# Features of an adder convolution read through a row pattern and written without gaps

### What does this kernel compute?

```python
# x: (8, 32, 512, 512) float32, weight: (32, 32, 3, 3)
x = x + blur5x5(gn(x))                      # layer 0, reflect padding

qx, qw = quantise(gn(x)), quantise(weight)  # layer 1, values -127 to 127
patches = ...                               # 3x3, padding 1
q_out = -sum(abs(patch - w), axis=(c, kh, kw))
x = x + q_out * INPUT_SCALE
```

### What does the change do?

The source of a feature is now a pattern of 16 rows of 512 values, 514 apart, that starts at the tap's row and column. The feature is written as 8192 values without gaps, the slots are that much shorter, and a matmul reads its row at a multiple of 512 in place of `row * 514 + kw`.

```diff
-        feat_d = sb("feat_d", [P, D_SLOTS, FEAT], BF16)
-        feat_a = sb("feat_a", [P, A_SLOTS, FEAT], BF16)
+        feat_d = sb("feat_d", [P, D_SLOTS, ROWS * W], BF16)
+        feat_a = sb("feat_a", [P, A_SLOTS, ROWS * W], BF16)
...
+        def taken(source, tap):
+
+            kh, kw = tap // 3, tap % 3
+            return xt[:, bass.ds(source + kh * QP, FEAT)].rearrange("p (r c) -> p r c", c=QP)[:, :, kw:kw + W]
+
+        def feature(feat, slot):
+            return feat[:, slot, :].rearrange("p (r c) -> p r c", c=W)
...
-                        nc.scalar.activation(feat_a[:, slot, :], xt[:, bass.ds(source + (tap // 3) * QP, FEAT)], ACT.Relu,
+                        nc.scalar.activation(feature(feat_a, slot), taken(source, tap), ACT.Relu,
...
-                        nc.vector.tensor_scalar(feat_d[:, slot, :], xt[:, bass.ds(source + (tap // 3) * QP, FEAT)],
+                        nc.vector.tensor_scalar(feature(feat_d, slot), taken(source, tap),
...
             def sum_feature(u, tap, f, slot, feat, free):
-                kw = tap % 3
...
-                            at = ((SETS * j + s) * RPB + r) * QP + kw
+                            at = ((SETS * j + s) * RPB + r) * W
```

### What did one profiled run look like?

One profiled execution on the slowest core, in us unless ns is written; L12 is line 12 of the kernel. 1 busy time (PEld: TensorE's weight loads), 2 busy tenths in 40 slices (PEclk: granted clock), 3 DMA queues, 4 the chain that ended last, 5 costly groups with the idle time before them and its releaser, 6 DMA issues.

```text
span 34056.6 us, 746125 instructions
## 1 busy us (share of the span) xinstructions
PE 27532.6 (81%) x320300; PEld 9864.3 (29%) x320300; DVE 33094.0 (97%) x15360; ACT 32528.9 (96%) x7474; POOL 9621.6 (28%) x1677
## 2 busy tenths in 40 slices
PE   7888888888888888888888888888888888766666
PEld 2232222322222322223222223222222232222222
DVE  4999999999999999999999999999999999999999
ACT  4999999999999999999999999999999999999999
POOL 1221124343311242433433432214332344200000
PEclk7999999999999999999999999999999999999999
DMA  3211111111111111111111111111111111111110
GB/s 114 55 43 40 45 46 40 42 44 44 43 40 49 43 40 45 46 40 43 42 46 43 40 46 45 40 43 46 42 43 42 46 43 40 42 24 21 24 24 17
DMA packets 707013, 1449.32 MB, mean 43 GB/s; under 512 B 152852, under 2 KB 284436, under 8 KB 695376
## 3 DMA queue, kind: packets, MB, share of 16 engines
q1 hardware_dynamic: 703568, 1398.62, 16.2%
HBM read 694.31 MB, written 672.14 MB: 40 GB/s over the span
## 4 chain that ended last, share of the span: by engine, by line
DVE 42%; issue 38%; PE 12%; ACT 6%; POOL 1%; DVEq 0%; ACTq 0%; POOLq 0%; SPq 0%; DMA 0%; PEld 0%
DVE feat_d L787 41%; PE sums L916 7%; ACT feat_a L607 5%; PE blurred L843 2%; PE blurred L847 1%; POOL spread L477 1%; ACT q_int L538 1%; PE sums L927 1%; PE blurred L870 0%; POOL coef L477 0%; PE blurred L862 0%; PE blurred L866 0%; ACT q_int L533 0%; POOL xin L464 0%; DVE q_int L706 0%
## 5 line engine op out<-in xcount | busy, mean ns | idle before, releaser
L787 DVE TENSOR_SCALAR feat_d<-xt,qw 128x8224 bf16 x14291 | 32543.4, 2357 | 425.4 <-PE sums L916 421.5
L607 ACT ACTIVATE feat_a<-xt,neg_qw 128x8224 bf16 (+1 forms) x4141 | 29361.2, 7155 | 691.4 <-PE sums L916 682.3
L916 PE MATMUL sums<-feat_d,sel 128*32 128x512 bf16 x228656 | 15550.4, 400 | 4436.1 <-DVE feat_d L787 4312.9
L916 PEld LDWEIGHTS sums<-feat_d,sel 128*32 128x32 bf16 x228656 | 5419.4, 100 | 15278.4 <-DVE feat_d L787 9131.5
L464 POOL COPY xin<-xin 128x8 f32<-128x8 f32 x516 | 7112.6, 13831 | 3252.9 <-DMA xin<-x 3252.9
L916 PE MATMUL sums<-feat_a,sel 128*32 128x512 bf16 x66256 | 4791.0, 413 | 1480.6 <-ACT feat_a L607 1477.6
L477 POOL TENSOR_TENSOR spread<-x_stats,moment 128x1 f32<-128x1 f32 x257 | 532.5, 2072 | 15074.9 <-DVE moment L689 10052.9
L843 PE MATMUL blurred<-xin,kept 128*128 128x512 f32 x7040 | 4000.5, 650 | 0.0
L916 PEld LDWEIGHTS sums<-feat_a,sel 128*32 128x32 bf16 x66256 | 1668.8, 102 | 4462.2 <-ACT feat_a L607 2105.5
L843 PEld LDWEIGHTS blurred<-xin,kept 128*128 128x128 f32 x7040 | 1073.8, 190 | 1543.9 <-issue 1523.6
L477 POOL TENSOR_TENSOR coef<-moment,neg_half 128x1 f32<-128x1 f32 x257 | 901.4, 3508 | 1456.4 <-DVE moment L695 773.4
(11 more groups left out here) (78 smaller groups left out, 4629.7 us busy)
## 6 DMA issues: line engine op xcount, KB each, us to landing
xin<-x SPq DMA_DIRECT2D x130, 2048.0 KB, 9.5
x_scratch<-xin SPq DMA_DIRECT2D x128, 2048.0 KB, 7.6
res<-x_scratch SPq DMA_DIRECT2D x4096, 64.0 KB, 2.1
out<-res SPq DMA_DIRECT2D x4096, 64.0 KB, 1.9
xt<-q_scratch SPq DMA_DIRECT2D x256, 578.2 KB, 9.5
q_scratch<-q_int SPq DMA_DIRECT2D x256, 514.0 KB, 9.2
halo<-xin SPq DMA_DIRECT2D x2390, 12.0 KB
feat_a<-xin SPq DMA_DIRECT2D x180, 12.0 KB
```

What stands on the lines that cost most here:

```text
L607: nc.scalar.activation(feat_a[:, slot, :], xt[:, bass.ds(source + (tap // 3) * QP, FEAT)], ACT.Relu, bias=neg_qw[:, (u * FU + f) * TAPS + ...
L787: nc.vector.tensor_scalar(feat_d[:, slot, :], xt[:, bass.ds(source + (tap // 3) * QP, FEAT)], qw[:, (u * FU + f) * TAPS + tap:(u * FU + f) ...
L916: ins = nc.tensor.matmul(sums[32 * j:32 * j + 32, u % 2, r * W:(r + 1) * W], sel[:, s * (FU + 1) + f, :], feat[:, slot, at:at + W], start= ...
```

### What were the times without the change?

| what | value |
|---|---|
| time, median of three | 34082.57 us |
| time of the profiled execution | 34058.4 us |
| its span | 34056.6 us |
| DVE busy | 33094.0 us (97%) |
| ACT busy | 32528.9 us (96%) |
| PE busy, matmuls | 27532.6 us (81%) |
| granted TensorE clock, mean | 0.941 |
| DMA engines, mean over the span | 43 GB/s |

### What happened to the run time?

New time over old: 0.9952, so close to no change.

The changed kernel took 33917.46 us, the median of five runs (33907.23 to 33924.32), against 34082.57 us before (five runs, 34041.45 to 34112.83): the ratio is 0.9952, 95% interval 0.9938 to 0.9966, so 165 us or 0.5% faster. Run again beside other runs of the kernel before it took 33947.61 us against 34095.46 us, 148 us less, with the same ratio and interval.

What follows compares the result with a forecast made beforehand. The prediction took VectorE to bound the kernel, with ScalarE nearly as full. Nearly all of VectorE's 119 us saving gave 34,083 - 115 = 33,968 us, forecast as 33,970 us, range 33,890 to 34,090 us.

Steps and rivals of the forecast that it cites:

- VectorE bounds the kernel: In the steady stretch VectorE is busy 25,623 of 26,000 us (98.5%), so its feature cost makes the time.
- a VectorE feature falls by 8.3 ns: VectorE's features: 32 fewer values at 0.261 ns each, to about 2349 ns; 14,291 features save 119 us.
- The row that was to show rows free of charge: VectorE instruction on 4096 values in 8 rows of 512, 1221 ns; gave 0.261 ns a value, no row price.
- a fixed part of 214 ns: VectorE feature of 2357 ns: what is left after 2143 ns for 8224 values at the streaming rate.
- a ScalarE feature falls by 27 ns: ScalarE's features: 0.832 ns a value, so 4141 features save 110 us.
- neither maker keeps the other waiting for longer: VectorE and ScalarE features shrink by the same third of a per cent, so the tables' fixed order stays balanced.
- TensorE's reads are no limit: TensorE's matmuls of features read the same 512 columns each; TensorE is busy 21,639 of 26,000 us.
- The sum of 115 us: Whole kernel: 34,083 - 115 = 33,968 us, the saving nearly all VectorE's.
- The term for VectorE: VectorE's saving on its 14,291 features, 119 us.
- the forecast of 33,970 us: Predicted time of the whole changed kernel, with 33,890 to 34,090 us as the range.
- The way to a slower kernel: Middle column's odd bf16 starts halve VectorE's rate: a third of its features take 4482 ns, adding some 10.2 ms.

### Why was the prediction right in direction and off in its parts?

The main cause of the 148 to 165 us: each feature has 32 values fewer, and VectorE, which is busy for 97% of the span, starts its 14,291 features 5.7 ns closer together. That is 81 us of VectorE's own time, about half of the gain. The other half is shorter waits of VectorE for a free slot, and it is known less well. With only VectorE's features changed the kernel was 97 us faster, with only ScalarE's 23 us, with both makers changed and TensorE's reads left as they were 112 us, and with TensorE's reads at multiples of 512 alone 41 us.

A large part of these waits hangs on something that the change doesn't touch, as the traces show. GpSimd (POOL) makes a term of the variance of the next group of channels, and TensorE, which takes its matmuls in order, stands idle when that comes late; the last section shows the rows of one such case. In the kernel before, 198 of the 425 us of VectorE's waits came within 20 us after one of 45 such waits of TensorE of over 2.5 us, though these stretches of 20 us fill under 3% of the span. After the change it was 162 of 361 us and 46 waits, in a second profile of the same kernel 203 of 403 us and 57 waits, and with the reads alone 143 of 395 us and 33 waits. All other waits of VectorE fell from 227 us to 199 and 200 us in the two profiles of the change. So two terms are alike in both profiles of the change: 76 to 81 us of VectorE's busy time and 27 to 28 us of these other waits. What is left moves with how often GpSimd is late, and that differs between two executions of one kernel.

- That VectorE bounds the kernel held. Its busy time and its waits before features account for 145 of the 151 us between the first two profiled spans.
- That a VectorE feature falls by 8.3 ns, 119 us in all, because a row pattern has no price of its own, was mis-sized. Thirty-two values are indeed worth 8.4 ns between starts: that is what a kernel gained whose features are one run of 8192 values, without rows. The 16 rows give back 2.7 ns, so 5.7 ns and 81 us are left. The row that was to show rows free of charge (4096 values in 8 rows, 1221 ns) gives a duration, and the working left a fixed part of 214 ns for the feature where the instruction on a single value took 154 ns. With 60 ns between them, a difference of 2.7 ns can't show there.
- That a ScalarE feature falls by 27 ns was near: 25 ns with ScalarE's form alone or with the old reads (7153 to 7128 ns). In the whole change it falls by 36 ns. ScalarE's shortening alone took 99 us off its busy time on features and was worth 23 us of the kernel's time, with an interval that reaches zero.
- That neither maker keeps the other waiting for longer put VectorE's waits at no change. They fell by 64 us in the first profile of the change and by 22 us in the second.
- That TensorE's reads are no limit and count for nothing did not hold as it stood. With only the reads moved, to columns that are not the tap's, the kernel was 41 us faster, with TensorE itself busy for 80% of the span. VectorE's busy time stayed; ScalarE's features got 11 ns shorter, 39 us of its busy time. In that profile VectorE waited 55 us less behind late results of GpSimd and 24 us more elsewhere, so whether the addresses paid or the shifted timing is open.
- The sum of 115 us, taken almost wholly from VectorE, came out 33 to 50 us short. The term for VectorE was 38 us too large, while the shorter waits were missing. These two errors partly cancel, so it is partly luck that the forecast of 33,970 us lies within 22 to 53 us of the two measurements.
- The way to a slower kernel, VectorE at half its rate on rows that start on an odd value, did not come about: in the first profile of the change all 14,291 features lie between 2330 and 2401 ns, and about a third of them start there. The Trainium skill, in "Vector Engine (DVE) Microarchitecture Reference", section 5.1, says that 4-byte alignment makes no difference to the choice of VectorE's faster modes; the trace agrees, by that narrow spread.

What stays open is how TensorE's reads slow ScalarE. The Trainium skill, in "SBUF — State Buffer", section "Who interferes with whom", holds that TensorE and ScalarE never wait for anyone there. Here the same ScalarE instruction had a median of 7153 ns with reads at `row * 514 + kw` and 7142 ns with reads at `row * 512`, and the new form 7128 and 7117 ns; the measurement decides, and ScalarE's time goes with TensorE's reads by some 11 ns in 7.1 us. It shows within one trace too: before, ScalarE's features had a median of 7155 ns where the granted TensorE clock was at 2.4 GHz throughout and 7142 ns where it was at 1.2 GHz for more than half of the feature; with the reads at `row * 512` these are 7143 and 7140 ns. But features beside which TensorE was busy for under 60% were no shorter (7158 ns before), so the mechanism isn't shown. Nor was it shown that those 11 ns are what made the 41 us.

### What carries over to other kernels?

Price a saving on a full engine by the distance between starts in an unbroken run, and not by mean durations, whose records overlap. Removing values pays at the streaming rate (8.4 ns for 32 values here), but turning one run into 16 rows costs a little on VectorE: 2.7 of the 8.4 ns for each feature, some 40 us of its busy time. The kernel with runs of 8192 values was 92 us faster than the one with rows, but it leaves out the shift of every later row and sums displaced values. So where the values lie contiguous, or can be made so, one run is better. Before a gain of a few tenths of a per cent is put down to one edit, look at the waits of more than one execution: here VectorE's differed by 42 us between two profiles of the same kernel.

### What did the runs show that was not expected?

- ScalarE's instruction time goes with the addresses that TensorE reads: 11 ns of 7.1 us, in both forms of the feature (medians of 7153 and 7142 ns, 7128 and 7117 ns).
- GpSimd copies 8 values in a time that VectorE sets. GpSimd in order of time, in the kernel before, and then VectorE in the same stretch:

```profile
15215.69 154.99 POOL L464 COPY xin<-xin 128x8 f32<-128x8 f32 x4 [26.98 <-DMA xin<-x]
15370.63 2.31 POOL L477 TENSOR_TENSOR spread<-x_stats,moment 128x1 f32<-128x1 f32 x1
```

```profile
15209.12 156.82 DVE L787 TENSOR_SCALAR feat_d<-xt,qw 128x8224 bf16 x69
15365.84 0.17 DVE L688 TENSOR_SCALAR moment<-scal 128x1 f32<-128x1 f32 x1
```

  The first of the four copies lasts 150.31 us, to 15,366.00 us, just after VectorE's run of features breaks off at 15,365.94. The Trainium skill, in "SBUF — State Buffer", section "Who interferes with whom", says that VectorE's two-port modes block GpSimd fully; the trace agrees, with 150 us for 8 values. Of the 516 copies in the kernel before, 42 lasted over 10 us, and each of them ended within 0.3 us of a break in VectorE's features; the shortest took 0.188 us.
- Such a copy can hold up VectorE itself. GpSimd, TensorE and VectorE in order of time, in the kernel before, and below them two stretches with their busy times and granted clock:

```profile
25118.03 155.36 POOL L464 COPY xin<-xin 128x8 f32<-128x8 f32 x4 [25.87 <-DMA xin<-x]
25273.34 2.30 POOL L477 TENSOR_TENSOR spread<-x_stats,moment 128x1 f32<-128x1 f32 x1
25275.83 2.10 POOL L477 TENSOR_TENSOR spread<-spread 128x1 f32<-128x1 f32 x1 [0.18 <-POOL spread L477]
```

```profile
25271.11 1.06 PE L916 MATMUL sums<-feat_d,sel 128*32 128x512 bf16 x16 [0.28 <-DVE feat_d L787]
25277.98 0.59 PE L824 MATMUL scal<-spread,kept 128*128 128x1 f32 x2 [5.80 <-POOL spread L477]
25278.43 0.56 PE L825 MATMUL scal<-x_stats,kept 128*128 128x1 f32 x2
25278.92 1.90 PE L916 MATMUL sums<-feat_d,sel 128*32 128x512 bf16 x16
```

```profile
25280.87 2.36 DVE L787 TENSOR_SCALAR feat_d<-xt,qw 128x8224 bf16 x1 [0.66 <-PE sums L916]
25284.70 2.36 DVE L787 TENSOR_SCALAR feat_d<-xt,qw 128x8224 bf16 x1 [1.47 <-PE sums L916]
25289.26 2.36 DVE L787 TENSOR_SCALAR feat_d<-xt,qw 128x8224 bf16 x1 [2.19 <-PE sums L916]
```

```profile
core 0: us, PE busy (x) PEld busy (x) DVE busy (x) ACT busy (x) POOL busy (x), PEclk, DMA share, GB/s
25240.00:25260.00 20.00, 17.25 (x176) 5.71 (x172) 20.00 (x10) 20.00 (x8) 20.00 (x1) 1.00 0.08 13
25274.30:25287.90 13.60, 9.92 (x56) 3.44 (x56) 10.63 (x6) 7.52 (x4) 6.35 (x5) 0.50 0.01 1
```

  GpSimd's `spread`, the term of the variance, stands behind the held copies. TensorE waits 5.80 us for it and sums no feature meanwhile. Its granted clock falls while it stands idle, from 1.00 (2.4 GHz) to 0.50 (1.2 GHz), and the 16 matmuls of a feature then take 1.90 us in place of 1.06. VectorE waits 4.3 us for slots.
- The run of 8192 values had fewer such cases. It had 16 copies of over 10 us and 23 of TensorE's waits of over 2.5 us, against 45 and 57 in the profile of the whole change beside it; VectorE's waits within 20 us after these were 82 us, against 203 us. So what the 92 us hold beyond VectorE's 42 us goes with GpSimd's late results. Why they are fewer there was not tried, and the two profiled executions were the fastest of one kernel and the slowest of the other.
